# A four-layer graph network: setup cut into pieces, and three softmax operands placed in PSUM

## What was changed

Setup: the block search now comes first, in five groups of five tiles, and each group's gathers start when it is done; the scans for the degrees follow. Some copies go to ScalarE, some loads to ScalarE's queue, and loads have semaphores of their own. The layer norm and the preparation of the counts stand between the issue of the degree gathers and their use. The gathers of blocks, of degree sums and of node rows take 128 rows, not 125. The zeroing of the table at starts (16 stores during setup) becomes 49 stores, one in each turn of the first pass. The first index loads of a pass are issued before its table is stored, and the first table is stored in thirds.

Softmax pass: the logits `lg` stay in the PSUM bank in which TensorE sums them; the gap (previous maximum minus new maximum plus reset term) and the decay factor made from it share another PSUM bank, which ScalarE first fills with the reset term. TensorE writes the next logits only when `lm` has been made from the old ones.

```diff
-        hold, lg, dm, lm, rr, ee, ev = (carve(GROUP) for _ in range(7))
+        hold, dm, lm, ee, ev = (carve(GROUP) for _ in range(5))
+        lg, gap = PS[:, 1, :], PS[:, 7, :]
+        SEARCH = [(5 * g, 5) for g in range(NT // 5)]
...
# SyncE
+                for s in range(2):
+                    if p in before:
+                        sp.wait_ge(gathered[before[p]][s], TURNS * landed(before[p]))
+                    if p in (0, 1, 5, 6):
+                        index_load(0, s)
...
-            for k in range(16):
-                sp.dma_start(zf[:, k * zc:(k + 1) * zc], rows[:, 0:zc]).then_inc(zeroed, 16)
...
+                        if p == 0:
+                            sp.dma_start(zf[:, bass.ds(n * 1024, 1024)], rows[:, 0:1024]).then_inc(zeroed, 16)
...
# GpSimd
-            pool.wait_ge(blk_ready, 1)
-            for t in range(NT):
-                nc.gpsimd.indirect_dma_start(blkrows[0:NP, t, :], None, blocks,
-                                             bass.IndirectOffsetOnAxis(blk_i[0:NP, t:t + 1], 0)).then_inc(blk_rows, 16)
-            pool.wait_ge(last_ready, 1)
+            for g, (t0, m) in enumerate(SEARCH):
+                pool.wait_ge(blk_ready, g + 1)
+                for t in range(t0, t0 + m):
+                    nc.gpsimd.indirect_dma_start(blkrows[:, t, :], None, blocks,
+                                                 bass.IndirectOffsetOnAxis(blk_i[:, t:t + 1], 0)).then_inc(blk_rows[g], 16)
             pool.wait_ge(q_w, 16)
-            for t in range(NT):
-                nc.gpsimd.indirect_dma_start(q4n[0:NP, t, :], None, Q4,
-                                             bass.IndirectOffsetOnAxis(last_i[0:NP, t:t + 1], 0)).then_inc(q_rows, 16)
+            for g, (t0, m) in enumerate(SEARCH):
+                pool.wait_ge(last_ready, g + 1)
+                for t in range(t0, t0 + m):
+                    nc.gpsimd.indirect_dma_start(q4n[:, t, :], None, Q4,
+                                                 bass.IndirectOffsetOnAxis(last_i[:, t:t + 1], 0)).then_inc(q_rows, 16)
...
                         nc.gpsimd.indirect_dma_start(dst_rows[:, t, :], None, STATES[p],
-                                                     bass.IndirectOffsetOnAxis(end_i[0:NP, t:t + 1], 0)
+                                                     bass.IndirectOffsetOnAxis(end_i[:, t:t + 1], 0)
...
# TensorE, softmax pass
-                nc.tensor.matmul(PS[:, 1, :], ident[:], dT[:, s, :], start=True, stop=False, skip_group_check=True)
                 pe.wait_ge(ev_ready, i + 1)
                 nc.tensor.matmul(PS[:, 2 + s, :], ident[:], dT[:, s, :], start=True, stop=False, skip_group_check=True)
+                pe.wait_ge(lm_ready, i + 1)
+                nc.tensor.matmul(lg, ident[:], dT[:, s, :], start=True, stop=False, skip_group_check=True)
                 pe.wait_ge(gathered[6][s], turn * 128 + 128)
...
# ScalarE, softmax pass
+            def reset_gap(i, s):
+
+                act.wait_ge(sums_ready, i)
+                act.wait_ge(nbig_ready, i + 1)
+                nc.scalar.copy(gap, nbig[:, s, :]).then_inc(gap_ready, 1)
...
-                nc.scalar.activation(rr, dm, ACT.Exp).then_inc(exp_ready, 1)
+                nc.scalar.activation(gap, dm, ACT.Exp).then_inc(exp_ready, 1)
...
# VectorE, softmax pass
-                    TT(lg, PS[:, 1, :], hold, ALU.add).then_inc(l_ready, 1)
+                    TT(lg, lg, hold, ALU.add).then_inc(l_ready, 1)
...
-                    TT(dm, mx[:, s, 0:GROUP], mx[:, s, 1:GROUP + 1], ALU.subtract).then_inc(dm0_ready, 1)
+                    dve.wait_ge(gap_ready, i + 1)
+                    TT(gap, gap, mx[:, s, 0:GROUP], ALU.add).then_inc(dm0_ready, 1)
                     dve.wait_ge(dm0_ready, i + 1)
-                    TT(dm, dm, nbig[:, s, :], ALU.add).then_inc(dm_ready, 1)
+                    TT(dm, gap, mx[:, s, 1:GROUP + 1], ALU.subtract).then_inc(dm_ready, 1)
...
-                    v.tensor_tensor_scan(ss[:, s, :], rr, ee, ss[:, 1 - s, GROUP - 1:GROUP], ALU.mult, ALU.add)
+                    v.tensor_tensor_scan(ss[:, s, :], gap, ee, ss[:, 1 - s, GROUP - 1:GROUP], ALU.mult, ALU.add)
                     dve.wait_ge(ev_ready, i + 3)
-                    v.tensor_tensor_scan(nn[:, s, :], rr, ev, nn[:, 1 - s, GROUP - 1:GROUP],
+                    v.tensor_tensor_scan(nn[:, s, :], gap, ev, nn[:, 1 - s, GROUP - 1:GROUP],
                                          ALU.mult, ALU.add).then_inc(sums_ready, 1)
```

More of the change, by code:

```diff
@@ L259, in banks @@
             return PS[:, a:a + n, :].rearrange("p b e -> p (b e)")
+        lg, gap = PS[:, 1, :], PS[:, 7, :]
         loaded = sem("loaded")
+        scan_in = sem("scan_in")
+        brow_in = sem("brow_in")
+        first_in = sem("first_in")
+        brow_ready = sem("brow_ready")
+        first_ready = sem("first_ready")
+        signs = sem("signs")
+        brow_t = sem("brow_t")
+        first_t = sem("first_t")
+        x_in = sem("x_in")
+        w_in = sem("w_in")
+        cnt_in = sem("cnt_in")
         consts = sem("consts")
@@ L270, in gnn_kernel @@
         blk_ready = sem("blk_ready")
-        blk_rows = sem("blk_rows")
+        blk_rows = [sem(f"blk_rows{g}") for g in range(5)]
         last_ready = sem("last_ready")
@@ L374, in gnn_kernel, with all_rows_of @@
         starts_rows = STARTS[0:EP, :].rearrange("(u i p c) w -> u i p c w", u=2, p=128, c=CPG)
+        def all_rows_of(p):
+            w = 192 if p == 6 else WIDTH[p]
+            return (rows192 if p == 6 else rows)[:, 0:NT * w].rearrange("p (t w) -> p t w", t=NT)
         def rows_of(p):
-            w = 192 if p == 6 else WIDTH[p]
-            return (rows192 if p == 6 else rows)[0:NP, 0:NT * w].rearrange("p (t w) -> p t w", t=NT)
+            return all_rows_of(p)[0:NP]
         def node_view(table, part):
@@ L451, in _, with load @@
         def _(sp):
[L452 to L464, removed]
-            sp.wait_ge(inited, 1)
+            def load(dst, src, done=loaded):
+                sp.dma_start(dst, src).then_inc(done, 16)
+            load(cur_i, dst_pad.rearrange("(p e) -> p e", p=128), scan_in)
+            load(prev_i, dst_prev.rearrange("(p e) -> p e", p=128), scan_in)
+            load(wr, w_rows, scan_in)
+            load(junk, w_seq, w_in)
+            load(src_ci, src_cols, cnt_in)
+            load(dst_ci, dst_cols, cnt_in)
+            load(xs[0:NP], x.rearrange("(t p) d -> p t d", p=NP), x_in)
+            load(midn[:], dst_pad[HALF:HALF + 1].partition_broadcast(128))
+            load(Wd1r[:], Wd1)
+            sp.wait_ge(signs, 3)
+            sp.dma_start(KEEP.rearrange("(p e) -> p e", p=128), keep8).then_inc(keep_w, 16)
+            sp.wait_ge(inited, 1)
+            for u in range(2):
+                q = slice(64 * u, 64 * u + 64)
+                load(Wd2b[q, q], Wd2)
+                load(bdc[q, 0:1], bd1.unsqueeze(1))
+                load(bdc[q, 1:2], bd2.unsqueeze(1))
+            sp.wait_ge(q_ready, 2)
+            sp.dma_start(Q4.rearrange("(p e) q -> p (e q)", p=128), qrows.rearrange("p e q -> p (e q)")).then_inc(q_w, 16)
             load(Wcat[0:64, :], W1pT)
@@ L517, in _, with index_load @@
             sp.dma_start(Wd1b[3:6, 64:128], WC).then_inc(dwdma, 16)
+            for s in range(2):
+                sp.wait_ge(out_done[1][s], 16)
+            zf = STARTS[0:EP, :].rearrange("(p r) w -> p (r w)", p=128)
             def pass_loads(p):
                 w, kd = WIDTH[p], KIND[p]
+                table = src_half if p == 6 else src_seq
+                b0 = NB * POS[p]
+                def index_load(n, s):
+                    sp.dma_start(idx[:, s, :], table[bass.ds(n * 2 + s, 1)].rearrange("o p k -> (o p) k")
+                                 ).then_inc(idx_in[kd][s], 16)
+                before = {1: 0, 5: 1, 6: 5}
+                for s in range(2):
+                    if p in before:
+                        sp.wait_ge(gathered[before[p]][s], TURNS * landed(before[p]))
+                    if p in (0, 1, 5, 6):
+                        index_load(0, s)
                 for k, (t0, m) in enumerate(thirds):
@@ L536, in batch_loads @@
                         sp.nop(nofuse=True)
-                    sp.dma_start(idx[:, s, :], table[bass.ds(b, 1)].rearrange("o p k -> (o p) k")).then_inc(idx_in[kd][s], 16)
+                    if not first or p in (2, 3, 4):
+                        index_load(n, s)
                     if p < 6:
@@ L592, in pass_loads @@
                 else:
+                    if p == 0:
+                        sp.dma_start(zf[:, 0:1024], rows[:, 0:1024]).then_inc(zeroed, 16)
                     with sp.Fori(1, TURNS) as n:
@@ L601, in _ @@
                     pass_loads(p)
+                for s in range(2):
+                    sp.wait_ge(gathered[4][s], TURNS * landed(4))
             pass_loads(5)
@@ L687, in _ @@
         def _(pe):
-            pe.wait_ge(tails, 1)
[L690 to L697, removed]
+            pe.wait_ge(brow_ready, 1)
```

(201 more changed lines are left out.)

112 lines of the change are left out of this document (21 added, 91 removed).

## The program it belongs to

```python
deg = segment_sum(w, tgt) + 1.0                      # for w >= 0 and for w < 0
dinv = where(deg > 0, rsqrt(deg), 0.0)
...
logits = w1[target] - w2[source] + d
e = exp(logits - segment_max(logits, target)[target])
a = e / segment_sum(e, target)[target]
out = segment_sum(a * (w3[source] + d), target)
```

## The kernel as it stood

| | us |
|---|---|
| time, median of three runs | 4728.14 |
| time of the profiled execution | 4732.34 |
| its span, first to last instruction | 4730.5 |
| VectorE busy in it | 3236.0 |
| GpSimd busy | 3163.3 |
| TensorE busy | 3131.9 |
| ScalarE busy | 1989.0 |
| VectorE busy of the first 262 us | 111.10 |
| GpSimd busy of the first 262 us | 93.87 |

### Profiler output for the unedited kernel

How to read it: one execution, slowest core, us unless ns; L and a number is a source line. 1 busy time by engine, 2 the same in 40 slices (tenths; PEclk the granted TensorE clock), 3 DMA queues, 4 the chain that set the end, 5 groups by cost and what they waited for, 6 DMA issues and landing times. The chain is left out here.

```text
span 4730.5 us, 69392 instructions
## 1 busy us (share of the span) xinstructions
PE 3131.9 (66%) x18007; PEld 2216.8 (47%) x18007; DVE 3236.0 (68%) x6059; ACT 1989.0 (42%) x2409; POOL 3163.3 (67%) x3124
## 2 busy tenths in 40 slices
PE   0076677666467666666467899999536676676672
PEld 0044444333334333343267788888425555555551
DVE  4377777777467777777754788878327777777776
ACT  0167777777457777777820111111103222322321
POOL 1477777777577777777600777777547777777774
PEclk9976666767666667766678999999658888888886
DMA  7144444444244444444300233333125555555552
GB/s 271 32 125 130 126 130 128 131 129 128 78 117 126 130 128 131 130 127 131 97 3 13 74 88 88 89 85 88 38 70 166 169 162 165 165 169 167 164 168 83
DMA packets 499554, 560.28 MB, mean 118 GB/s; under 512 B 251476, under 2 KB 346347, under 8 KB 497334
## 3 DMA queue, kind: packets, MB, share of 16 engines
q0 software_dynamic: 105712, 182.68, 16.2%
q10 hardware_dynamic: 120964, 231.70, 13.0%
q1 hardware_dynamic: 272834, 145.35, 11.6%
HBM read 290.96 MB, written 268.26 MB: 118 GB/s over the span
## 5 line engine op out<-in xcount | busy, mean ns | idle before, releaser
L659 POOL DMA_INDIRECT Rg<-table,idx x2156 | 2074.3, 962 | 985.4 <-issue 692.5
L1319 DVE TENSOR_TENSOR_SCAN Rg<-keep,Rg,PS 128x1024 f32<-128x1024 uint8 (+1 forms) x294 | 687.5, 2338 | 165.7 <-PE PS L722 154.3
L750 PE MATMUL PS<-ident,Rg 128*128 128x128 f32 (+1 forms) x2352 | 433.6, 340 | 421.4 <-DVE Rg L1319 421.4
L750 PEld LDWEIGHTS PS<-ident,Rg 128*128 128x128 f32 (+1 forms) x2352 | 360.7, 216 | 478.3 <-issue 478.3
L659 POOL DMA_INDIRECT Z<-table128a,idx x392 | 432.3, 1103 | 132.3 <-issue 117.1
L659 POOL DMA_INDIRECT Z<-table,idx x392 | 440.7, 1124 | 119.5 <-issue 109.4
L725 PE MATMUL PS<-ident,Rg 128*128 128x128 f32 (+1 forms) x2156 | 406.0, 338 | 150.3 <-DVE Rg L1337 97.3
L725 PEld LDWEIGHTS PS<-ident,Rg 128*128 128x128 f32 (+1 forms) x2156 | 303.8, 167 | 426.1 <-issue 421.9
L1337 DVE TENSOR_TENSOR Rg<-Rg,wq 128x1024 f32<-128x1024 f32 x196 | 240.2, 1225 | 349.8 <-DMA Rg<-table,idx 349.8
L736 PE MATMUL PS<-rows,Z 125*128 125x192 bf16 x4900 | 428.5, 249 | 35.1 <-DVE Z L1490 35.1
L736 PEld LDWEIGHTS PS<-rows,Z 125*128 125x128 bf16 x4900 | 405.4, 99 | 56.8 <-issue 55.8
(11 more groups left out here) (275 smaller groups left out, 5636.0 us busy)
## 6 DMA issues: line engine op xcount, KB each, us to landing
states<-Rg ACTq DMA_DIRECT2D x196, 512.0 KB
states<-Z ACTq DMA_DIRECT2D x98, 768.0 KB
keep<-keep_flags SPq DMA_DIRECT2D x294, 128.0 KB, 3.0
Rg<-table,idx POOLq DMA_INDIRECT x2156
w_at_starts<-rows SPq DMA_DIRECT2D x16, 1568.0 KB, 26.8
encoded_attr<-Rg ACTq DMA_DIRECT2D x98, 256.0 KB
states<-Rg ACTq DMA_DIRECT2D x98, 256.0 KB
Z<-w_at_starts SPq DMA_DIRECT2D x196, 128.0 KB
```

What stands on the lines that cost most here:

```text
L659: nc.gpsimd.indirect_dma_start(ring[:, s, to, 0:w], None, table, bass.IndirectOffsetOnAxis(idx[:, s, k:k + 1], 0)).then_inc(gathered[p][s] ...
L750: last = nc.tensor.transpose(u_slot(p, s)[:, k * w:(k + 1) * w], i, ident[0:w, 0:w])
L1319: v.tensor_tensor_scan(SC[0:w, s, :], keep[0:w, s, :], t_slot(p, s).rearrange("p b e -> p (b e)")[0:w, :], SC[0:w, 1 - s, BATCH - 1:BATCH] ...
```

## Forecast, written ahead of the run

Setup was taken as a chain through VectorE and GpSimd, the softmax pass as bound by GpSimd's gather issue; savings of 105 + 24 + 88 = 217 us gave about 4505 us, range 4450 to 4565.

## On the chip

Run time went down by 4.5%.

The changed kernel took 4513.55 us (median of four runs, 4511.82 to 4520.09) against 4727.61 us for the kernel before, timed beside it: a ratio of 0.955, with a 95% interval of 0.9533 to 0.9566. The spans of the two profiled executions are 4518.3 and 4730.5 us, 212.2 us apart.

What follows compares the result with a forecast made beforehand.

Steps and rivals of the forecast that it cites:

- the two stretches that pay: Setup, a chain through VectorE and GpSimd, and the softmax pass, bound by GpSimd's gather issue: 105 and 88 us less.
- the collision of gathers with VectorE's operations in SBUF: Softmax pass: a gather takes 0.94 us beside an operation reading PSUM, 1.56 us beside a scan staying in SBUF.
- setup: Before the first pass: search first, block gathers beside it, first batch's gathers near 114 us, not 219.72: 105 us less.
- softmax pass: A batch of eight gathers goes from 11.5 to 10.6 us: 0.9 us over 98 batches, 88 us less.
- node rows by 128-row gathers, and earlier index loads: Ends of four passes: 0.24 us less per node-row gather, 24 us together; earlier index loads give about 5 us.
- zeroing beside the first pass: Zeroing as DMA traffic inside the first pass takes back about the 5 us that earlier index loads give.
- a floor of 10.1 us a batch under the gathers: Softmax pass: eight gathers at 0.94 us and the same idle time as before make 10.1 us a batch.
- a loop through the logits' bank: Softmax pass: TensorE's sums tied to VectorE's `lm`, 9.6 to 11.8 us, counted as 10.6; at 14 us, time is 4845 us.
- the last step: End of setup, after the degree gathers: 17 us for the degrees, the table in thirds and its landing.

## Looking back

### Why the prediction was right, and which terms were off

The forecast was 4505 us, 4450 to 4565; 4513.55 was measured. Direction, the two stretches that pay, and the collision of gathers with VectorE's operations in SBUF were right. That the sum came out near the truth was in part luck, since its errors cancelled. There is a slip in its last step too: 217 us off the 4728.14 us of the kernel before are 4511 us, not 4505.

| term | forecast, us | measured, us |
|---|---|---|
| setup | -105 | -93.4 |
| softmax pass | -88 | -119.1 |
| node rows by 128-row gathers, and earlier index loads | -29 | -27.8 |
| zeroing beside the first pass | +5 | +28.1 |
| sum | -217 | -212.2 |

**The main cause.** The largest part of the gain, 119 us of 212, is the softmax pass (1147.9 us before, 1028.9 after), and all but some 6 us of it comes from this: VectorE no longer runs operations with both operands in SBUF beside GpSimd's gathers. Before, six of its nine operations of 512 columns a batch were of that kind; after, each has an operand in PSUM. The mean gather went from 1.10 to 1.12 us down to 0.944, with no fewer of them. With the logits and the gap put back into SBUF and every wait and the order left as changed, gathers went back to 1.10 to 1.11 us, the pass to 1141.7 us and the kernel to 4634.5 us. The second part, 93 us, is setup: VectorE's first work on loaded data begins at 14.3 us, not 40.9; from there to the degree gathers it takes 48.8 us, not 97.6, since the 25 block gathers run beside the search and the scans; and the layer norm and the preparation of the counts lie beside the degree gathers, so that from their data to the table's store it takes 9.6 us, not 24.4. With the setup part and the softmax pass of the kernel before, the kernel took 4637.6 us, where the kernel before took 4738.0 on the same chip; how the 93 us divide among the pieces of setup is read from the timeline, as they were not undone one by one.

The Trainium skill states the rule behind it, in "SBUF — State Buffer", section "Who interferes with whom": a VectorE instruction with at most one SBUF input, outside the two-port modes, does not contend with GpSimd, while one with two SBUF inputs contends with a GpSimd instruction that reads SBUF. The traces agree: gathers that begin inside a scan with its factor in PSUM take 0.94 us, inside the same scan with both operands in SBUF 1.56 us (medians of 167 and 90 gathers that begin at least 0.3 us ahead of a scan's end).

**The softmax term was mis-sized, and what binds after the change was right for two batches in three.** The prediction put a floor of 10.1 us a batch under the gathers, and above it a loop through the logits' bank (VectorE's `lm`, the logits less the running maximum; then TensorE's next sums; then VectorE's next scan) that it guessed at 10.6 us, between 9.6 and 11.8, without a working. The gathers do not bind any more: with half of them left out, the pass took 1026.4 us against 1028.9. But the pace is 10.2 us: from the second group of the first batch's gathers (3432.17 us) to that of the last (4423.85) lie 97 batches in 991.7 us. That is a mean of two kinds of batches: counted from `lm` to `lm` between 3440 and 4425 us, 63 batches in which VectorE's first scan waits for TensorE take 10.8 us each, and 32 in which it does not, so that VectorE's own work sets the pace, take 9.2. On average the loop and the gathers (eight at 1.25 us from one to the next, 10.0 us) are now nearly balanced. Saved were 1.2 us a batch, not the 0.9 of the forecast. That the limit moved is to be read from the waits. Before, 3540 to 4640 us (engine and line, what it waited for: us in total, times, longest us):

```profile
PE PS L910 <- DMA Z<-table,idx: 300.3, 94, 7.5
...
DVE Z L1560 <- PE PS L915: 210.5, 88, 7.5
```

After, 3450 to 4400 us:

```profile
PE PS L942 <- DVE Z L1644: 186.5, 92, 2.1
...
DVE Z L1628 <- PE PS L953: 92.7, 61, 3.9
...
POOL Z L693 <- PE PS L953: 19.9, 38, 1.2
...
PE PS L948 <- DMA Z<-table,idx: 1.2, 1, 1.2
```

TensorE waited 3.2 us a batch for gathered rows (300.3 us over 94 waits); after, it waits for them once, and instead 2.0 us a batch for `lm`, the wait that the change added.

**Setup: the last step was sized too short.** The prediction expected the table of degree sums stored at about 65 us, 32 us of degree gathers, and 17 us for the degrees, the table in thirds and its landing. The degree gathers began at 63.1 us and took 35.8 us to their data, nearly 4 us more, some of them 1.5 to 1.8 us long beside operations of the layer norm and of the counts' preparation in SBUF. The last step took 27.5 us. SyncE issued the first table store at 108.47 us although the table's last third was ready at 105.2, because it stood first at a wait for the centred weights (105.57), behind which the index loads and the table come; and from the store's issue to the first gather it took 17.9 us, as long as before the change.

**The zeroing was the step that failed.** The zeroing of the table at starts moved from setup into the first pass, as 49 stores, and the prediction let that traffic cost about 5 us. It cost 28.1: with the stores beside them the gathered rows landed later (3.51 us, not 2.71, from the start of a batch's last gather to the product that waits for it). So VectorE's product of rows and weights, which has both operands in SBUF, more often began ahead of a gather and stretched it, and the mean gather of that pass rose from 0.960 to 0.995 us. With sixteen stores of the same bytes in setup instead, the landing took 2.75 us, the mean gather 0.964 us, and the pass 1022.5 us.

**Node rows and index loads came out in their sum.** A gather of 128 rows took 0.944 us where one of 125 took 1.21. Of the 24 us that were counted for them the four fetches of 25 gathers gave 19.5 (128.6 us from first to last gather, together, not 148.0): an extra 1.8 us of idle time behind the first gather of three of them took a part. The index loads issued early cut GpSimd's wait for them ahead of the softmax pass from 3.9 to 0.3 us. What gave the last 5 of the 27.8 us was not taken apart.

### What to carry to other kernels

Where GpSimd's gathers set the pace, look at each VectorE operation that runs beside them for two SBUF operands, and put one operand into PSUM, where TensorE leaves a bank: here it cost VectorE nothing (0.69 us for 512 columns, and 1.27 us for a scan, either way) and gave 1.2 us a batch. Check before what loop comes next, since reusing a bank in place ties its writer to its last reader. Work that is moved off a path into the shadow of a pass is paid by that pass if it changes when the pass's engines meet, even where there seems to be room: here the DMA engines' busy share in the first pass only went from 0.42 to 0.47.

### What the runs showed of the hardware

A gather of 125 rows occupied GpSimd for 1.21 us and landed after 3.3 us (median of the node-row fetches), one of 128 rows for 0.944 us and 2.5 us: three rows more were cheaper. The Trainium skill, in "DMA: Bandwidth & Descriptors", section "Why a DMA increments its semaphore by 16 and not by 1", says that a transfer is spread over the largest number of DMA engines, up to 16, that divides the slowest dimension of both its sides. By that page I estimate 5 engines for 125 rows and 16 for 128; the traces show the two durations, and no run here shows the engines to be the reason.

In three of the four places where the changed kernel makes it, the 128-row fetch of node rows has 2.07 us of idle time between its first and second gather (2.06 in the softmax pass, 2.07 in the first two passes), where the 125-row fetch of the first pass had 0.31. With half of the softmax pass's gathers left out, that pass's fetch has 0.30 us there too, so the idle time seems to depend on what runs ahead of the fetch. What GpSimd does in it is not shown by the trace.
